# Flamingo layer on one core: five key blocks of 118, and where the softmax denominators are scaled

### What does this kernel compute?

```python
# x (2, 512, 128), ctx (2, 77, 128); 8 heads of 128
ln = layernorm(x);  xn = layernorm(ctx)
q = ln @ Wq + bq
k, v = split(concat([xn, ln], axis=1) @ Wkv + bkv)      # 77 + 512 = 589 keys
attn = softmax(q * 128**-0.5 @ k.T)                     # per batch and head: 512 x 589
x = x + tanh(g_xattn) * ((attn @ v) @ Wo + bo)
x = x + tanh(g_ffn) * moe(layernorm(x))                 # 8 experts, top 2, and a shared one
```

### What was edited?

The 589 keys are cut into five blocks of 118 (the fifth has 117 real ones) instead of four of 128 and one of 77. The DMA still turns four blocks, each kept 128 wide in `halves` with zeros in the last ten columns; TensorE turns the fifth. Elementwise work on a tile covers 590 columns instead of 640. The denominators, four columns for each unit, are multiplied by 1/S_P on ScalarE after the fourth exponential; VectorE's reciprocal then gives the factors, where it was a reciprocal and a multiplication.

```diff
+KB = 118
+REST = KEYS - QT * KB
-PADDED = KT * P
+PADDED = KT * KB
...
-        recip = sb("recip", [P, 2 * QT])
+        shrunk = sb("shrunk", [P, 2 * QT])
-        pt_c = sb("pt_c", [CTX, 2, 2, SEQ], F16)
+        pt_c = sb("pt_c", [REST, 2, 2, SEQ], F16)
...
+            pool.memset(halves[:, :, :, :, :, KB:].rearrange("q p t k a c -> q (p t k a) c"), 0.0)
             pool.tensor_copy(ident_h[:, :], ident[:, :]).then_inc(consts, 1)
...
-                pool.tensor_scalar(halves[:, p, t, :, 0, :], probs[:, p, t, :, :], scaled[:, p * QT + t:p * QT + t + 1], 1.0,
+                pool.tensor_scalar(halves[:, p, t, :, 0, 0:KB], probs[:, p, t, :, :], scaled[:, p * QT + t:p * QT + t + 1], 1.0,
                                    ALU.mult, ALU.mult).then_inc(hi_pool, 1)
...
+            def denominators(u, p):
+
+                c = slice(p * QT, p * QT + QT)
+                act.wait_ge(exp_done, u * QT + QT)
+                act.activation(shrunk[:, c], denom[:, c], ACT.Copy, scale=1.0 / S_P).then_inc(denom_ready, 1)
...
                     for t in range(2, QT):
                         exponentials(u + 2, t, p)
+                    denominators(u + 2, p)
...
-                dve.wait_ge(exp_done, u * QT + QT)
-                dve.reciprocal(recip[:, c], denom[:, c]).then_inc(recip_done, 1)
-                dve.wait_ge(recip_done, u + 1)
-                dve.tensor_scalar(scaled[:, c], recip[:, c], S_P, None, ALU.mult).then_inc(scaled_ready, 1)
+                dve.wait_ge(denom_ready, u + 1)
+                dve.reciprocal(scaled[:, c], shrunk[:, c]).then_inc(scaled_ready, 1)
...
-                dve.scalar_tensor_tensor(halves[:, p, t, :, 1, :], probs[:, p, t, :, :], scaled[:, p * QT + t:p * QT + t + 1],
-                                         halves[:, p, t, :, 0, :], ALU.mult, ALU.subtract).then_inc(lo_done, 1)
+                dve.scalar_tensor_tensor(halves[:, p, t, :, 1, 0:KB], probs[:, p, t, :, :], scaled[:, p * QT + t:p * QT + t + 1],
+                                         halves[:, p, t, :, 0, 0:KB], ALU.mult, ALU.subtract).then_inc(lo_done, 1)
...
-                        last = pe.transpose(dst[0:CTX, at:at + P], halves[:, p, t, QT, a, 0:CTX], ident_h[:, :])
+                        last = pe.transpose(dst[0:REST, at:at + P], halves[:, p, t, QT, a, 0:REST], ident_h[:, :])
...
-                        last = split_product(ps_o[:, bass.ds(dst_at, P)], (v_hi[:, v], v_lo[:, v]),
-                                             (pt[:, p, 2 * k, q], pt[:, p, 2 * k + 1, q]), start=False, stop=False)
+                        last = split_product(ps_o[:, bass.ds(dst_at, P)], (v_hi[0:KB, v], v_lo[0:KB, v]),
+                                             (pt[0:KB, p, 2 * k, q], pt[0:KB, p, 2 * k + 1, q]), start=False, stop=False)
```

More of the change, by code:

```diff
@@ L198, in flamingo_layer @@
         scores_ready, shift_ready = sem("scores_ready"), sem("shift_ready")
-        exp_done, recip_done, scaled_ready = sem("exp_done"), sem("recip_done"), sem("scaled_ready")
+        exp_done, denom_ready, scaled_ready = sem("exp_done"), sem("denom_ready"), sem("scaled_ready")
         hi_pool, hi_act, lo_done = sem("hi_pool"), sem("hi_act"), sem("lo_done")
@@ L443, in high @@
                     act.wait_ge(ctx_turned, u - 1)
-                act.activation(halves[:, p, t, :, 0, :], probs[:, p, t, :, :], ACT.Copy,
+                act.activation(halves[:, p, t, :, 0, 0:KB], probs[:, p, t, :, :], ACT.Copy,
                                scale=scaled[:, p * QT + t:p * QT + t + 1]).then_inc(hi_act, 1)
@@ L450, in keep_context @@
                 act.wait_ge(weighed, u * QT)
-                act.activation(pt_c[:, p, :, :].rearrange("k a q -> k (a q)"), ps_t[0][0:CTX, :].bitcast(F16),
+                act.activation(pt_c[:, p, :, :].rearrange("k a q -> k (a q)"), ps_t[0][0:REST, :].bitcast(F16),
                                ACT.Copy).then_inc(ctx_kept, 1)
@@ L498, in _ @@
                         values_high(b * (2 * QT) + (QUERY_JOBS + s * PREP + c),
-                                    b * (KT * INNER) + ((s * PREP + c) // 2 * INNER + c % 2 * SEQ), P, c)
+                                    b * (KT * INNER) + ((s * PREP + c) // 2 * INNER + c % 2 * SEQ), KB, c)
                         if (s, c) in ((0, 2), (1, 2)):
                             exponentials(0, b * 2 + s, 0)
+            denominators(0, 0)
             for n in range(MEDIA_JOBS):
                 at = (n // 2 * KT + QT) * INNER + n % 2 * SEQ
-                values_high(QUERY_JOBS + TOKEN_JOBS + n, at, CTX, n)
+                values_high(QUERY_JOBS + TOKEN_JOBS + n, at, REST, n)
             for t in range(QT):
@@ L508, in _ @@
                     high(0, QT - 1, 0)
+            denominators(1, 1)
             act.wait_ge(sums_ready, 1)
@@ L719, in _ @@
                         values_low(b * (2 * QT) + (QUERY_JOBS + s * PREP + c),
-                                   b * (KT * INNER) + ((s * PREP + c) // 2 * INNER + c % 2 * SEQ), P, c)
+                                   b * (KT * INNER) + ((s * PREP + c) // 2 * INNER + c % 2 * SEQ), KB, c)
             for n in range(MEDIA_JOBS):
                 at = (n // 2 * KT + QT) * INNER + n % 2 * SEQ
-                values_low(QUERY_JOBS + TOKEN_JOBS + n, at, CTX, n)
+                values_low(QUERY_JOBS + TOKEN_JOBS + n, at, REST, n)
             row_recip(0, 0)
@@ L1032, in weigh @@
                         q = slice(t * P, (t + 1) * P)
-                        last = split_product(ps_o[:, bass.ds(dst_at, P)], (v_hi[:, v], v_lo[:, v]),
-                                             (pt[:, p, 2 * k, q], pt[:, p, 2 * k + 1, q]), start=False, stop=False)
+                        last = split_product(ps_o[:, bass.ds(dst_at, P)], (v_hi[0:KB, v], v_lo[0:KB, v]),
+                                             (pt[0:KB, p, 2 * k, q], pt[0:KB, p, 2 * k + 1, q]), start=False, stop=False)
                     else:
-                        last = split_product(ps_o[:, bass.ds(dst_at, SEQ)], (v_hi[0:CTX, v], v_lo[0:CTX, v]),
+                        last = split_product(ps_o[:, bass.ds(dst_at, SEQ)], (v_hi[0:REST, v], v_lo[0:REST, v]),
                                              (pt_c[:, p, 0, :], pt_c[:, p, 1, :]), start=False, stop=False)
@@ L1063, in _ @@
                     for c in range(PREP):
-                        values(b * (2 * QT) + (QUERY_JOBS + s * PREP + c), b * KEYS + (s * PREP + c) // 2 * P, P, c % 2, c)
+                        values(b * (2 * QT) + (QUERY_JOBS + s * PREP + c), b * KEYS + (s * PREP + c) // 2 * KB, KB, c % 2, c)
             for n in range(MEDIA_JOBS):
-                values(QUERY_JOBS + TOKEN_JOBS + n, n // 2 * KEYS + SEQ, CTX, n % 2, n)
+                values(QUERY_JOBS + TOKEN_JOBS + n, n // 2 * KEYS + QT * KB, REST, n % 2, n)
             for t in range(QT):
```

### What does the profiler show before the change?

One profiled execution on the slowest core, in us unless ns is written; L12 is line 12 of the kernel. 1 busy time (PEld: TensorE's weight loads), 2 busy tenths in 40 slices (PEclk: granted clock), 3 DMA queues, 4 the chain that ended last, 5 costly groups with the idle time before them and its releaser, 6 DMA issues.

```text
span 246.3 us, 6603 instructions
## 1 busy us (share of the span) xinstructions
PE 231.8 (94%) x2212; PEld 152.9 (62%) x2212; DVE 216.9 (88%) x504; ACT 162.5 (66%) x305; POOL 93.3 (38%) x120
## 2 busy tenths in 40 slices
PE   7999999999999999999989899879999999999992
PEld 2845344656777677767757577637757566656562
DVE  2589999999999999999999988982989998878786
ACT  2489799476977777887847776554675655665651
POOL 6500000430444432344429433098665931131310
PEclk9799999999999999999999999999999999999998
DMA  6980000075566676666595559743000000100001
GB/s 225 422 368 3 1 1 0 3 170 128 130 141 145 139 170 140 141 145 134 132 170 128 132 114 144 159 100 85 4 0 3 0 0 0 45 0 0 0 1 43
DMA packets 71546, 23.81 MB, mean 97 GB/s; under 512 B 67758, under 2 KB 71015, under 8 KB 71399
## 3 DMA queue, kind: packets, MB, share of 16 engines
q1 hardware_dynamic: 71328, 23.47, 39.2%
q10 hardware_dynamic: 199, 0.09, 0.1%
HBM read 6.26 MB, written 0.52 MB: 28 GB/s over the span
## 4 chain that ended last, share of the span: by engine, by line
DVE 47%; PE 24%; issue 18%; ACT 6%; POOL 2%; DVEq 2%; ACTq 0%; POOLq 0%
DVE halves L680 15%; DVE w_att L665 11%; DVE x_tok L846 6%; DVE v_lo L823 5%; ACT g_hi L535 4%; PE ps_s L909 3%; PE ps_s L911 2%; PE ps_s L910 2%; PE ps_t L916 2%; POOL halves L299 2%; DVE w_s L688 2%; PE ps_o L909 2%; PE ps_t L909 2%; PE ps_t L911 2%; PE ps_t L910 2%
## 5 line engine op out<-in xcount | busy, mean ns | idle before, releaser
L299 POOL TENSOR_SCALAR halves<-w_att,scaled 128x640 f16<-128x640 f32 x48 | 45.0, 954 | 101.2 <-DVE scaled L674 101.2
L437 ACT ACTIVATE w_att<-w_att,shift 128x589 f32<-128x589 f32 (+1 forms) x64 | 49.9, 781 | 31.4 <-DVE w_att L665 31.3
L680 DVE SCALAR_TENSOR_TENSOR halves<-w_att,scaled,halves 128x640 f16<-128x640 f32 x64 | 58.6, 936 | 1.2 <-POOL halves L299 1.2
L665 DVE TENSOR_SCALAR_CACHE_REDUCE w_att<-ps_s 128x589 f32<-128x589 f32 (+1 forms) x64 | 48.3, 765 | 2.7 <-PE ps_s L911 2.7
L909 PE MATMUL ps_o<-pt,v_hi 128*128 128x128 f16 x256 | 47.6, 220 | 3.0 <-DMA pt<-halves 3.0
L910 PE MATMUL ps_o<-pt,v_hi 128*128 128x128 f16 x256 | 47.3, 219 | 0.0
L911 PE MATMUL ps_o<-pt,v_lo 128*128 128x128 f16 x256 | 47.3, 219 | 0.0
L909 PE MATMUL ps_s<-kv_hi,g_hi 128*128 (+2 forms) x128 | 37.0, 290 | 0.8 <-DVE w_att L665 0.8
L910 PE MATMUL ps_s<-kv_lo,g_hi 128*128 (+2 forms) x128 | 36.9, 289 | 0.0
L530 ACT ACTIVATE v_hi<-ps_s 128x512 f32<-128x512 f32 x36 | 21.5, 598 | 21.9 <-PE ps_s L911 21.8
L911 PE MATMUL ps_s<-kv_hi,g_lo 128*128 (+2 forms) x128 | 31.1, 289 | 0.0
(11 more groups left out here) (168 smaller groups left out, 492.3 us busy)
## 6 DMA issues: line engine op xcount, KB each, us to landing
w_s<-in_w_ffn SPq DMA_DIRECT2D x1, 3456.0 KB, 15.5
pt<-halves SPq DMA_TRANSPOSE x64, 2.8
x_tok<-in_x SPq DMA_DIRECT2D x2, 256.0 KB, 5.1
w_att<-in_wk_t SPq DMA_DIRECT2D x1, 512.0 KB, 5.0
w_att<-in_wq_t SPq DMA_DIRECT2D x1, 512.0 KB, 5.9
w_att<-in_wv_t SPq DMA_DIRECT2D x1, 512.0 KB, 7.0
pt<-in_L_xattn_Wo SPq DMA_DIRECT2D x1, 512.0 KB, 7.9
out<-x_tok SPq DMA_DIRECT2D x1, 256.0 KB, 2.3
```

What stands on the lines that cost most here:

```text
L299: pool.tensor_scalar(halves[:, p, t, :, 0, :], probs[:, p, t, :, :], scaled[:, p * QT + t:p * QT + t + 1], 1.0, ALU.mult, ALU.mult).then_i ...
L437: act.activation(e, e, ACT.Exp, scale=-1.0, bias=shift[:, c], accum_out=denom[:, c]).then_inc(exp_done, 1)
L665: dve.tensor_scalar(w_att[:, bass.ds((p * QT + t) * PADDED, KEYS)], ps_s[bank][:, 0:KEYS], -EXP_SCALE, None, ALU.mult, ALU.min, accum_out= ...
L680: dve.scalar_tensor_tensor(halves[:, p, t, :, 1, :], probs[:, p, t, :, :], scaled[:, p * QT + t:p * QT + t + 1], halves[:, p, t, :, 0, :], ...
```

### How fast was the old version?

| | |
|---|---|
| time, median of 3 runs | 248.11 us (245.98 to 248.23) |
| the profiled execution: time, span | 248.11 us, 246.3 us |
| PE busy over the span | 231.8 us (94%) |
| DVE busy | 216.9 us (88%) |
| ACT busy | 162.5 us (66%) |
| POOL busy | 93.3 us (38%) |
| chain of waits that ended last, by engine | DVE 47%, PE 24%, issue 18%, ACT 6% |
| 100 to 130 us, of 30: PE, DVE, ACT busy | 28.80, 29.77, 22.12 us |
| transposing DMA of a tile's halves, issue to landing, median | 2.8 us (64 of them) |

### What was predicted before the run?

The prediction took VectorE as full in the attention, with the ring through TensorE limiting the gain. Of at most 5.6 us it counted 2.8 over 14 units, charged 0.1 for ScalarE, and forecast 245.4 us, likely 242.3 to 248.6.

### Did it help?

New time over old: 1.0195, so slower.

The changed kernel takes 252.92 us (251.76 to 255.86, 4 runs) where the kernel before takes 248.17 us: the ratio is 1.0195, 95% interval 1.011 to 1.028. That is slower and clear of the noise; whether by more or less than 2% stays open. The profiled execution took 251.76 us with a span of 250.0 us. I had forecast 245.4 us.

The account below looks back on a forecast made before the run.

Parts of the forecast that it names:

- Matmuls keep their count and columns, the transposing DMA its size: In the attention: TensorE's matmul count and columns and the DMA's transfer size stay unchanged; the DMA was put at 2.8 us.
- The ring: Attention turn: first low half, DMA transpose, weighing, fifth block's transposes, scores, second maximum; under 0.1 us to spare, limiting the gain.
- VectorE's saving: Attention, per unit: 0.2 us from the dropped multiplication and wait, 0.2 from four shorter low halves; 5.6 us upper bound.
- ScalarE's small activation: Scaling step before the reciprocal, where ScalarE had finished 0.6 us early in the looped units; charged 0.1 us in total.
- late denominators: Turns without expert weights: each factor waits 0.3 us, halves slip, kernel ends at 249.5 us; no chance of its own.
- The gain forecast, 2.8 us: Attention: 0.2 us for each of 8 looped units and 0.2 us for each of 6 later ones.

### Why was the prediction wrong?

I had forecast 245.4 us, and the changed kernel takes 252.30 us where the kernel before takes 248.17. The main cause of the loss is where the tile of halves lies in SBUF. The change shortened the buffer in front of it by 1,600 bytes per partition, so that the tile which the transposing DMA reads began 448 bytes past a multiple of 512. With that the median transpose took 3.3 us to land instead of 2.8. With 64 unused bytes added to the changed kernel, and nothing else, the DMA was back at 2.8 us and the time went from 252.30 to 247.47 us. The kernel before, with only the tiles behind its buffer of probabilities shifted by 448 bytes, went from 248.36 to 255.27 us. With the source at a multiple of 512 and the destination 448 past one it was 247.38 us, so the reads carry it, and with the source at an odd multiple of 256 it was 247.49 us.

The Trainium skill, in "DMA: Bandwidth & Descriptors", section "How a descriptor splits into AXI transactions", says that a read transaction must begin at a multiple of 256 bytes, and that a read which starts off one fetches bytes it doesn't use. The runs agree in what counts: the source mattered and not the destination, an odd multiple of 256 was as fast as a multiple of 512, and 192 bytes past a multiple of 256 was slow. The unused bytes themselves no row shows: the queue counts 23.47 MB in both kernels.

The steps of the forecast, one by one:

- **"Matmuls keep their count and columns, the transposing DMA its size", and so its 2.8 us.** This is the step that failed. The size stayed (71,328 packets, 23.47 MB on the queue in both), the time for it did not. I had taken the duration of an operation that wasn't edited as fixed, and not asked what a shorter tile does to the addresses behind it.
- **The ring.** I had said that the first low half, its transpose by DMA, the weighing, the fifth block's transposes and the scores come back to the second maximum with under 0.1 us to spare. That held, and it is why a slower DMA showed almost in full: from the end of the low half to the first weighing matmul 3.79 us instead of 3.15, a turn 7.74 instead of 7.27 us. The sum closes: in that turn the DMA itself went from 2.70 to 3.33 us, the low half in front of it from 0.98 to 0.83 us, and 0.63 more with 0.15 less is what the turn grew by, to 0.01 us. I had used the ring only as a limit on the gain and not for what it makes of a delay.
- **VectorE's saving.** Sized well, and worth little here. A low half went from a median of 875 to 828 ns in the looped turns (I had taken 0.05 us), and from the reciprocal's start to the next maximum it is 0.09 us instead of 0.34 (I had taken 0.2 off). Over the kernel VectorE is busy 7.3 us less, and its maxima wait 11 us more for TensorE.
- **ScalarE's small activation.** I had charged 0.1 us for it, and named late denominators as the strongest way to a slower kernel. In the looped turn read, the activation began at 89.94 us and took 0.21, and VectorE's reciprocal began at 91.27: 1.1 us to spare. In the later turns, without expert weights, which that way was about, the least margin was 0.25 us. VectorE waited for it once in the whole kernel, for 0.4 us at 52.8 us. With VectorE making the factors in two steps and the tiles left where they were, the time was 252.36 us, within 0.1 of the changed kernel.
- **The gain forecast, 2.8 us.** With the source placed well and the factors left wholly to VectorE, the blocks of 118 gave 2.3 us (248.36 to 246.08 us, ratio 0.9946, interval 0.990 to 0.9992). With ScalarE's scaling as well, the same placement gave 247.47 us. So the blocks bring about what I had expected of both parts, and the second part, once the DMA is fast, gives 1.4 us of it back. That the blocks alone come near the forecast is in part luck. I had taken 0.2 us for each looped turn, of which the shorter low half on the ring explains 0.05. The best version gained 0.12 us in each (7.15 against 7.27 us), because its first low half took 0.86 us instead of 0.98: some of that is the narrower block, and the rest is that it no longer starts so soon behind a GpSimd operation (0.68 us instead of 0.49), which I had not foreseen.

That last loss isn't ScalarE's work. With one step less on VectorE, GpSimd starts earlier against it, and the first low half, which is on the ring, runs into a GpSimd operation that has just begun: 1.22 us instead of 0.86. The 0.36 us are the difference between the turns, 7.52 against 7.15 us, and the pattern is the same in all seven turns between 62 and 108 us. This is read from the traces; a run that moves GpSimd alone wasn't made.

### What carries over to other kernels?

When a change resizes a tile, write down the start addresses of all tiles behind it before and after, and look first at those that a DMA reads: here a source 192 bytes past a multiple of 256 made a transpose 0.5 us longer, and a few unused bytes repaired it. When a ring through several engines has no slack, price each link in both directions, also the links that the diff doesn't edit. And once the ring is tight, time taken from an engine that also waits on it can come back as a wait, or move a neighbour into a collision.

### What did the runs show of the hardware?

- The transposing DMA from SBUF to SBUF: 2.8 us from issue to landing with the source at a multiple of 512 or at an odd multiple of 256 bytes in the partition, 3.3 us at 448 past a multiple of 512, in all three kernels that had it so. Only these three places were run. The destination's place didn't matter (2.8 us at 448 past).
- VectorE's low half, which reads two tensors from SBUF, and GpSimd's multiplication hinder each other when one starts early in the other's run, and the later one pays: a low half that starts 0.17 us into a GpSimd operation takes 1.22 us instead of 0.82, and a GpSimd operation that starts just behind a low half 1.35 instead of 0.77 (GpSimd's spans are rough in a profile). The further into the GpSimd operation a low half of 590 columns starts, the less it pays: in the changed kernel 1.31 us at 0.07 us into it (at 116.30 us), 1.16 at 0.23 (62.56) and 0.94 at 0.44 (124.19). Each time its start and what it takes above 0.83 us add up to about 0.55 us, as if it were held until then; a low half that starts 0.64 us into the operation (at 132.94 us) takes its usual 0.83. The Trainium skill, in "GPSIMD Engine Reference", section "Specifications", says that GpSimd shares its SBUF interfaces with VectorE and contends with VectorE instructions that have two SBUF inputs; both traces agree.
- Between the two, who is hit hangs on a shift of about 0.2 us. VectorE's total busy time doesn't tell it: 212.8 us in the kernel whose factors are made by VectorE in two steps (246.08 us), 212.0 us in the one with ScalarE's scaling (247.47 us).
